# Block 0 of a fused graph network: the node table loaded tile by tile, the value weight apart from query and key weight, and an early activation table

## The chip, the cores and the metric

The kernel runs on one core of one Trainium2 chip. The metric is the device time of one execution in microseconds (us). Lower is better. The kernel before took 1347.97 us, the median of three runs (1346.82 to 1350.48).

## The reference

Four graph blocks are applied in turn to a table `x` of 625 nodes with 512 features, over 10000 edges (`src`, `dst`), each followed by `x = layernorm(x + block(x))`. Only block 0 begins with work that the change touches:

```
h = layer_norm(node_feature, ln1_g, ln1_b)
qkv = (h @ Wqkv + bqkv).reshape(N, 3, H, DH)
q = qkv[:, 0] * D ** (-0.5)
k = qkv[:, 1]
v = qkv[:, 2]
logits = jnp.einsum('ehd,ehd->eh', q[src], k[dst])
a = logits + dist_attn + path_attn
e = jnp.exp(a - mx[dst])          # mx, s: maximum and sum over each dst
sa = e / s[dst]
agg = jax.ops.segment_sum(v[src] * sa[:, :, None], dst, num_segments=N).reshape(N, D)
h1 = node_feature + agg @ Wo + bo
return h1 + gelu(layer_norm(h1, ln2_g, ln2_b) @ W1 + b1) @ W2 + b2
```

Here N is 625, D is 512, H is 8. Block 1 has four layers of sparse attention and a small network, whose layer norms are scaled and shifted by factors computed from one noise level per node. Block 2 is a small network with neighbours added, and block 3 is an eight-head attention over the edges. All of it stays.

## The kernel before

The program is written out by hand for each engine, and engines wait for each other by named semaphores. The 625 nodes are 5 tiles (NT) of 125 rows, and the 512 features are 4 tiles (FT) of 128. The 10000 edges are 20 groups of 4 chunks of 125. Everything is kept on the chip between blocks, except for some scratch tables.

SyncE (SP) issues every plain DMA, in the order in which the code lists them. It begins with the two index tables, then `x` in two DMAs (`node_transfer`, L441 to L444: rows 0 to 111 of all five tiles in one, rows 112 to 124 in the other), the table of column constants `cols`, the weight `WQKV` as one DMA of 3 MB, the row of value biases, the noise levels, small weights, bias rows and their picking matrix (BPICKF), and the edge attributes.

The start of block 0 runs so:

1. DVE turns the indices into floats and builds the one-hot rows of edge group 0 (`onehot_group`, L942 to L950: 8 comparisons for a group).
2. `norm` (L918 to L931) does the layer norm. For each tile DVE computes statistics (L925) and their aggregate (L927), POOL the inverse root (`powers`, L584 and L585), and DVE one pass later the scaled tile (L930). DVE waits for `ld_x` once, ahead of the first tile.
3. PE transposes each tile (`norm_columns`, L1585). The transposed tiles t0 to t3 are copied out of PSUM with gain and offset, the even ones by ACT (`tile_norm`, L664), the odd ones by DVE (L959).
4. PE makes V for all nodes (`all_rows`, L1523), and then for each 128 features Q and K (`query_key`, L1507), from one wait for `WQKV`.
5. Meanwhile DVE waits for the noise levels and bias rows, splits the biases, prepares the sine, builds one-hot groups 1 and 2 and adds the value bias to V (`row_bias`, L987). ACT takes the sine, whose result PE needs only late in this stretch.
6. V goes to a scratch table, and POOL gathers its rows for each edge (L600). PE counts edges per pair of nodes from one-hot rows (L1647), makes all scores (L1507), and these are gathered and used for the messages.

PSUM is handed out by a ring of four slots (`PsumRing`). The keys run t0 to t3, v0 to v2, q0, k0, q1, k1, q2, k2, hid, q3, k3, cond. The matmuls of a key wait until the one four places ahead is copied out: k0 waits for v0, q1 for v1, k1 for v2.

Semaphores for the layer norms are separate for each block in the kernel before (`var_ready`, `var_ready1`, `var_ready3`).

## Time and profile before

| What | Value |
|---|---|
| Median time of three runs | 1347.97 us |
| Span of the profiled execution | 1344.7 us |
| Busy in the span: PE, PE weight loads, DVE | 86%, 66%, 65% |
| Busy in the span: ACT, POOL | 34%, 20% |
| Mean granted TensorE clock | 0.924 of full speed |
| First statistics of block 0 start | 9.75 us |
| First matmul for V starts | 20.54 us |
| Last matmul of the run of Q, K and conditions ends | 76.2 us |

The profile has one execution. Its span goes from the first to the last instruction. The page gives no time of this execution outside of its span, so the table has the median of the timed runs beside it, which is 3.3 us longer than the span. In the timeline, a row gives the start, the time taken by the instructions merged in it, and in brackets how long the engine had been idle before and what released it. SPq rows are DMA issues, and a DMA lands later than it is issued. PEld rows are weight loads, which run beside the matmuls.
### The profile page before, as it was taken

To read this page: it belongs to the slowest core of one execution; us is meant where nothing else is said; L and a number is where in the kernel's file an instruction comes from. 1 tells how busy PE (TensorE), PEld (TensorE's weight loads), DVE (VectorE), ACT (ScalarE), POOL (GpSimd) and SP (SyncE) were. 2 spreads that over 40 slices of the span, in tenths; PEclk is the share of its full clock that TensorE was granted. 3 is DMA by queue.
4 is the path that set the end of the run, shared out by engine and by line. 5 is a ranking of instruction groups with operands and counts; after the bars stand their busy time and mean duration, and the time that the engine had idled before them with its cause. 6 is when DMAs were issued, how large, how long until landed. Compare 5 with 4: busy or idle time off the path is not lost.

```text
span 1344.7 us, 15018 instructions
## 1 busy us (share of the span) xinstructions
PE 1161.8 (86%) x5730; PEld 886.8 (66%) x5730; DVE 869.9 (65%) x1535; ACT 462.3 (34%) x683; POOL 266.3 (20%) x318
## 2 busy tenths in 40 slices
PE   5997736567888997899999999999999999879885
PEld 2654523334468975897779877798779877646553
DVE  6687745545654258567776667667766567955885
ACT  1111640000014432436235353246234442315783
POOL 1266238888500001000110001000100001110001
PEclk9988867788899998899999999999999999868898
DMA  6256993223151142020010301011011221100001
GB/s 183 67 151 175 271 255 69 52 46 71 14 163 56 33 132 103 7 100 27 32 63 1 102 25 64 32 63 64 22 42 32 102 62 33 39 0 1 1 1 38
DMA packets 47961, 93.95 MB, mean 70 GB/s; under 512 B 17258, under 2 KB 17658, under 8 KB 46476
## 3 DMA queue, kind: packets, MB, share of 16 engines
q1 hardware_dynamic: 27396, 71.77, 16.9%
q0 software_dynamic: 20480, 20.99, 6.7%
q8 instruction: 61, 1.00, 0.3%
q14 instruction: 24, 0.20, 0.0%
HBM read 74.65 MB, written 17.91 MB: 69 GB/s over the span
## 4 chain that ended last, share of the span: by engine, by line
PE 62%; DVE 14%; POOL 10%; ACT 5%; issue 4%; DMA 4%; SPq 0%; DVEq 0%; POOLq 0%; ACTq 0%
PE ps L1507 14%; PE ps L1560 14%; PE ps L1535 10%; POOL logit_ring L606 6%; PE ps L1540 5%; PE ps L1702 4%; PE ps L1594 4%; POOL arena L600 3%; PE ps L1673 2%; DMA logits_scratch<-arena 2%; PE ps L1523 2%; DVE arena L949 2%; ACT arena L804 1%; DVE arena L1456 1%; DVE weight_low L1194 1%
## 5 line engine op out<-in xcount | busy, mean ns | idle before, releaser
L1507 PE MATMUL ps<-arena 125*128 125x314 f32 (+5 forms) x820 | 227.7, 460 | 13.1 <-DVE neg_max L1063 8.9
L1507 PEld LDWEIGHTS ps<-arena 125*128 125x128 f32 (+5 forms) x820 | 143.7, 189 | 86.6 <-DVE neg_max L1063 14.3
L1673 PE MATMUL ps<-arena 125*125 125x512 f32 x192 | 119.4, 716 | 68.2 <-DVE arena L1092 68.2
L584 POOL TENSOR_TENSOR var_eps<-mean_var,ln_consts 125x1 f32<-125x1 f32 x65 | 14.2, 219 | 785.3 <-DVE mean_var L1210 565.1
L600 POOL DMA_INDIRECT arena<-value_scratch,src_idx x80 | 99.6, 1245 | 71.9 <-DMA logits_scratch<-arena 35.3
L606 POOL DMA_INDIRECT logit_ring<-logits_scratch,pair_idx x80 | 106.0, 1325 | 24.4 <-issue 24.4
L1594 PE MATMUL ps<-ident,arena 125*125 125x125 f32 x625 | 81.3, 284 | 16.1 <-ACT arena L880 7.7
L1594 PEld LDWEIGHTS ps<-ident,arena 125*125 125x125 f32 x625 | 76.0, 195 | 25.8 <-ACT arena L880 8.7
L1673 PEld LDWEIGHTS ps<-arena 125*125 125x125 f32 x192 | 32.7, 213 | 70.5 <-issue 70.0
L1674 PEld LDWEIGHTS ps<-arena 125*125 125x125 f32 x192 | 39.9, 208 | 54.7 <-issue 54.6
L1535 PE MATMUL ps<-input_high,weight_high 128*128 128x314 f32 x320 | 73.0, 309 | 2.7 <-DVE weight_low L1194 2.7
L804 ACT ACTIVATE arena<-arena,neg_max 125x628 f32<-125x628 f32 x80 | 64.7, 812 | 23.2 <-DVE neg_max L1314 23.2
L1535 PE MATMUL ps<-input_high,weight_low 128*128 128x314 f32 x320 | 72.4, 308 | 0.0
L1194 DVE TENSOR_TENSOR weight_low<-arena,weight_high 128x2048 fp32r<-128x2048 f32 x24 | 54.9, 2287 | 23.4 <-ACT weight_high L775 23.4
L785 ACT ACTIVATE input_high<-ps 128x500 fp32r<-128x500 f32 x40 | 23.6, 591 | 118.2 <-PE ps L1743 118.2
L714 ACT ACTIVATE arena<-edge_logits 125x32 f32<-125x32 f32 x20 | 4.6, 229 | 171.3 <-DVE edge_logits L1087 171.3
L1314 DVE CUSTOM_DVE_ANT_0 arena<-ps,arena 125x628 f32<-125x628 f32 x80 | 60.8, 807 | 3.5 <-PE ps L1507 2.9
L811 ACT ACTIVATE arena<-ps 125x625 f32<-125x625 f32 x48 | 33.2, 693 | 71.3 <-PE ps L1594 71.3
L1535 PEld LDWEIGHTS ps<-input_high,weight_high 128*128 128x128 f32 x320 | 53.6, 189 | 3.5 <-DVE weight_low L1194 3.5
L775 ACT ACTIVATE weight_high<-arena 128x2048 fp32r<-128x2048 f32 x24 | 45.7, 1906 | 25.9 <-DMA arena<-in_wk 25.9
L1087 DVE TENSOR_TENSOR edge_logits<-logit_ring,arena 125x32 f32<-125x32 f32 x20 | 3.7, 187 | 77.7 <-DMA logit_ring<-logits_scratch,pair_idx 77.7
L1092 DVE TENSOR_TENSOR arena<-arena 125x512 f32<-125x512 f32 x80 | 50.1, 688 | 5.9 <-ACT arena L714 5.9
(276 smaller groups left out, 2667.3 us busy)
## 6 DMA issues: line engine op xcount, KB each, us to landing
logits_scratch<-arena SPq DMA_DIRECT2D x5, 2187.5 KB
arena<-in_m_w SPq DMA_DIRECT2D x8, 1024.0 KB, 6.4
arena<-in_w_up SPq DMA_DIRECT2D x4, 1024.0 KB, 8.4
arena<-in_w_down SPq DMA_DIRECT2D x4, 1024.0 KB, 10.1
arena<-in_wq SPq DMA_DIRECT2D x4, 1024.0 KB, 5.2
arena<-in_wk SPq DMA_DIRECT2D x4, 1024.0 KB, 5.2
arena<-in_wv SPq DMA_DIRECT2D x4, 1024.0 KB, 5.2
arena<-in_wo SPq DMA_DIRECT2D x4, 1024.0 KB, 5.3
```

Source lines behind the costliest of these rows:

```text
L600: g.indirect_dma_start(VG[slot][:, u, :], None, v0_d, bass.IndirectOffsetOnAxis(ap=src_i[:, c:c + 1], axis=0)).then_inc(sig(landed[0]), 16)
L606: g.indirect_dma_start(lg_ring[:, group % 4, u * H0:(u + 1) * H0], None, logits_d, bass.IndirectOffsetOnAxis(ap=pair_i[:, c:c + 1], axis=0 ...
L804: a.activation(P[:, h % 2, t, :], P[:, h % 2, t, :], ACT.Exp, scale=-1.0, bias=negm[:, h % 2, t:t + 1], accum_out=psums[:, h % 2, t:t + 1] ...
L1194: v.tensor_tensor(WLOW[n][:, :, :], WEIGHT[n], WHIGH[n][:, :, :].bitcast(f32), ALU.subtract).then_inc(sig(name + "_low"), 1)
L1314: B.release(("s", i, h, t), v.tensor_tensor_reduce(out=halves(P[:, h % 2, t, :]), in0=B.halves(("s", i, h, t)), in1=halves(LC[:, t, :]), s ...
L1507: last = mm(out_view[:, place:place + HALF_W], w, r[:, lo:lo + HALF_W], start=n == 0, stop=n == len(pairs) - 1 and not open_end)
L1535: mm(r.view(key, 128)[:, place:place + HALF_W], w[:, c, part], x_high[:, c, lo:lo + HALF_W], start=c == 0 and w is high, stop=False)
L1540: last = mm(r.view(key, 128)[:, place:place + HALF_W], high[:, c, part], x_low[:, c, lo:lo + HALF_W], start=False, stop=c == FT - 1)
L1560: last = mm(r.view(key)[:, 512 * b:512 * b + 512], x_part[:, c, tile], w_part[:, c, :], start=bias is None and c == 0 and m == 0, stop=c = ...
L1594: last = nc.tensor.transpose(r.view(key)[:, 128 * t:128 * t + TILE], tile(t), ident[0:TILE, 0:TILE])
L1673: mm(ps[0:TILE, 512 * j:512 * j + 512], onehot, VG[slot][:, u, :], start=False, stop=True, skip_group_check=True)
L1702: last = mm(A.view(("down", pair_n))[:, 512 * b:512 * b + 512], x_part[:, c, tile], w_part[:, c, :], start=False, stop=f == FF0 - 1 and m ...
```

## The change

In the stream of SP, `x` goes first. Rows 112 to 124 of all tiles are one DMA, and rows 0 to 111 are five, one per tile. They signal three semaphores: `x_first` (the tail rows and tile 0), `x_second` (tiles 1 and 2) and `x_third` (tiles 3 and 4). Then come `cols` and the value part of `WQKV` (1 MB), after them the indices, the value bias row, and the query and key part (2 MB). DVE waits in `norm` for each tile's own semaphore, and the index conversion and one-hot group 0 stand behind the copies of t1 and t3. PE waits for the value part ahead of V and for the other part ahead of Q and K. ACT has one more activation of one element at its head, which needs nothing but a zeroed constant, and its first table load stands in front of that. The layer norms and row loads of all blocks share one set of semaphores, with counts that go on.

The diff; the parts left out rename semaphores in blocks 1 and 3 in the same way as those shown.

```diff
--- before.py
+++ after.py
@@ -343,6 +344,8 @@
             return BankPlan(ps, sig(name + "_filled"), [sig(f"{name}_evacuated{s}") for s in range(8)], keys)
 
         PAIRS = [(0, 1), (2, 3), (4,)]
+        X_PARTS = ("x_first", "x_second", "x_second", "x_third", "x_third")
+        LAYER_NORMS, BACK_NORMS = 3 * NT, (3 + 2 * LAYERS) * NT
         A = ring("front", [("t", k) for k in range(FT)] + [("v", n) for n in range(3)]
                  + [(n, k) for k in range(FT - 1) for n in "qk"]
                  + [("hid",), ("q", FT - 1), ("k", FT - 1), ("cond",)]
...
@@ -443,12 +446,15 @@
                 for part in (slice(0, 112), slice(112, TILE)):
                     sp.dma_start(dst[part], src[part]).then_inc(sig(name), 16)
 
+            load(X[112:TILE], rows_view(x)[112:TILE], "x_first")
+            for t in range(NT):
+                load(X[0:112, t, :], rows_view(x)[0:112, t, :], X_PARTS[t])
+            load(cols[:, :], cols_d, "cols")
+            load(WQKV[:, :, 2 * D:3 * D], feat_view(w_qkv)[:, :, 2 * D:3 * D], "w_v0")
             load(dst_i[:, :], dst_t, "idx")
             load(src_i[:, :], src_t, "idx")
-            node_transfer(X, rows_view(x), "ld_x")
-            load(cols[:, :], cols_d, "cols")
-            load(WQKV, feat_view(w_qkv), "wqkv")
-            load(ROWS[:, 0, :], rows0.partition_broadcast(TILE), "rows0")
+            load(ROWS[:, 0, :], rows0.partition_broadcast(TILE), "rows")
+            load(WQKV[:, :, 0:2 * D], feat_view(w_qkv)[:, :, 0:2 * D], "w_qk0")
             load(NOISE[:, 0:NODES], noise.rearrange("n o -> o n").partition_broadcast(2 * NFREQ), "noise")
             load(fw1[:, :], f_w1, "fw")
             load(fw2[:, :], f_w2, "fw")
...
@@ -640,13 +646,13 @@
             powers(front, pool_chain, NT)
             powers(front, pool_chain, 2 * NT)
             for n in range(2 * LAYERS):
-                powers((sig("var_ready1"), sig("rstd_ready1")), pool_chain, n * NT)
+                powers(front, pool_chain, LAYER_NORMS + n * NT)
             B.wait_filled(pool, ("m1", LAYERS - 1, FT - 1))
             g.tensor_copy(PICKG, ident[0:2 * H3, H3:2 * H3].unsqueeze(2).to_broadcast([2 * H3, H3, TILE])).then_inc(sig("pick_ready"), 1)
             for n in range(2):
-                powers((sig("var_ready3"), sig("rstd_ready3")), pool_chain, n * NT)
+                powers(front, pool_chain, BACK_NORMS + n * NT)
             for t in range(NT):
-                pool.wait_ge(sig("var_ready3"), 2 * NT + t + 1)
+                pool.wait_ge(sig("var_ready"), BACK_NORMS + 2 * NT + t + 1)
                 pool_chain(pool, g.tensor_tensor(vare[:, t:t + 1], mv[:, t, 1:2], lnc[:, 0:1], ALU.add))
                 pool_chain(pool, g.tensor_tensor(rstd[:, t:t + 1], vare[:, t:t + 1], lnc[:, 1:2], ALU.pow))
                 g.tensor_tensor(centre[:, t:t + 1], mv[:, t, 0:1], rstd[:, t:t + 1], ALU.mult).then_inc(sig("centre_ready"), 1)
...
@@ -669,6 +675,8 @@
                 A.wait_filled(act, ("k", k))
                 A.release(("k", k), a.activation(halves(KT0[:, k, :]), A.halves(("k", k), 128), ACT.Identity, bias=col("bk", k)))
 
+            act.wait_ge(sig("zeros_ready"), 1)
+            a.activation(warm[:, :], zero16[:, 0:1], ACT.Identity)
             act.wait_ge(sig("ld_cols"), 16)
             for k in range(0, FT, 2):
                 tile_norm(k, "ln1_g", "ln1_b", "t")
...
@@ -935,10 +943,6 @@
             v.memset(YT[:, :, NODES:W], 0.0)
             v.memset(NOISE[:, NODES:W], 0.0)
 
-            dve.wait_ge(sig("ld_idx"), 32)
-            v.tensor_copy(src_f[:, :], src_i[:, :])
-            dve_chain(dve, v.tensor_copy(dst_f[:, :], dst_i[:, :]))
-
             def onehot_group(group):
 
                 if group >= AHEAD:
...
@@ -949,16 +953,21 @@
                     last = v.tensor_scalar(OH16[:, 1, slot, :], iota16[0:TILE, :], src_f[:, c:c + 1], None, ALU.is_equal)
                 last.then_inc(sig("onehot_ready"), 1)
 
-            dve.wait_ge(sig("iota_ready"), 1)
-            onehot_group(0)
-            dve.wait_ge(sig("ld_x"), 32)
-            norm(front, 0, XN)
+            def tile_landed(t):
+                dve.wait_ge(sig("ld_" + X_PARTS[t]), 32)
+
+            norm(front, 0, XN, tile_landed)
             dve.wait_ge(sig("ld_cols"), 16)
             for k in range(1, FT, 2):
                 A.wait_filled(dve, ("t", k))
                 A.release(("t", k), v.tensor_scalar(tiled(YT[:, k, :]), A.blocks(("t", k), NT, 128),
                                                     col("ln1_g", k), col("ln1_b", k), ALU.mult, ALU.add))
 
+            dve.wait_ge(sig("ld_idx"), 32)
+            v.tensor_copy(src_f[:, :], src_i[:, :])
+            dve_chain(dve, v.tensor_copy(dst_f[:, :], dst_i[:, :]))
+            dve.wait_ge(sig("iota_ready"), 1)
+            onehot_group(0)
             dve.wait_ge(sig("ld_noise"), 16)
             v.memset(condT[STACK:CONTRACT, :], 1.0)
             dve.wait_ge(sig("ld_bias"), 32)
...
@@ -1138,7 +1147,7 @@
 
             up_low(0)
             up_low(1)
-            dve.wait_ge(sig("ld_x"), 64)
+            dve.wait_ge(sig("ld_x"), 32)
             norm(front, NT, XN, add_rows(A, "o"))
             for k in range(1, FT, 2):
                 A.wait_filled(dve, ("t2", k))
...
@@ -1596,7 +1604,7 @@
 
             pe.wait_ge(sig("ident_ready"), 1)
             norm_columns(A, ("t",), XN, "xn_ready", 0)
-            pe.wait_ge(sig("ld_wqkv"), 16)
+            pe.wait_ge(sig("ld_w_v0"), 16)
 
             all_rows(A, "v", YT, WQKV[:, :, 2 * D:3 * D], arrived=out_of_psum(A, "t"))
 
...
@@ -1604,6 +1612,7 @@
                 columns(A, ("q", k), lambda c: WQKV[:, c, 128 * k:128 * (k + 1)], YT)
                 columns(A, ("k", k), lambda c: WQKV[:, c, D + 128 * k:D + 128 * (k + 1)], YT)
 
+            pe.wait_ge(sig("ld_w_qk0"), 16)
             for k in range(FT - 1):
                 query_key(k)
             pe.wait_ge(sig("ld_fw"), 32)
```

SP, the head of its stream. First before (`in_x` is the node table, `in_w_qkv` the weight of 4 times 1536 columns):

```order
L439 DMA dst_idx<-in_dst_t 125x80
L439 DMA src_idx<-in_src_t 125x80
L444 DMA arena<-in_x 112x5x512
L444 DMA arena<-in_x 13x5x512
L439 DMA cols<-in_cols_d 128x99
L439 DMA arena<-in_w_qkv 128x4x1536
L439 DMA arena<-in_rows 125x512
L439 DMA arena<-in_noise 64x625
```

and now:

```order
L442 DMA arena<-in_x 13x5x512
L442 DMA arena<-in_x 112x512 x5
L442 DMA cols<-in_cols_d 128x99
L442 DMA arena<-in_w_qkv 128x4x512
L442 DMA dst_idx<-in_dst_t 125x80
L442 DMA src_idx<-in_src_t 125x80
L442 DMA arena<-in_rows 125x512
L442 DMA arena<-in_w_qkv 128x4x1024
L442 DMA arena<-in_noise 64x625
```

The node table is ahead of the indices and in six pieces, and the weight is in two pieces with the indices and the bias row between them.

DVE, from its head (`iota_row` with an index is a one-hot comparison, BN_STATS and BN_AGGR are the statistics of one tile). First before, with the head, and behind the dots the end of one-hot group 0:

```order
L939 CAST src_f<-src_idx 125x80 [waits ld_idx]
L940 CAST dst_f<-dst_idx 125x80
L948 TENSOR_SCALAR arena<-iota_row,dst_f 125x628 [waits iota_ready,dve_chain]
L949 TENSOR_SCALAR arena<-iota_row,src_f 125x628
...
L948 TENSOR_SCALAR arena<-iota_row,dst_f 125x628
L949 TENSOR_SCALAR arena<-iota_row,src_f 125x628
L925 BN_STATS bn_stats<-arena 125x6 [waits ld_x]
L927 BN_AGGR mean_var<-bn_stats 125x2 [waits dve_chain]
L925 BN_STATS bn_stats<-arena 125x6
```

and now, with the head, and behind the dots the copies of t1 and t3 and what follows them:

```order
L933 BN_STATS bn_stats<-arena 125x6 [waits ld_x_first]
L935 BN_AGGR mean_var<-bn_stats 125x2 [waits dve_chain]
L933 BN_STATS bn_stats<-arena 125x6 [waits ld_x_second]
L935 BN_AGGR mean_var<-bn_stats 125x2 [waits dve_chain]
L938 TENSOR_SCALAR arena<-arena,mean_var,rstd 125x512 [waits rstd_ready]
...
L963 TENSOR_SCALAR arena<-ps,cols 128x625 [waits front_filled,ld_cols]
L963 TENSOR_SCALAR arena<-ps,cols 128x625 [waits front_filled]
L967 CAST src_f<-src_idx 125x80 [waits ld_idx]
L968 CAST dst_f<-dst_idx 125x80
L952 TENSOR_SCALAR arena<-iota_row,dst_f 125x628 [waits iota_ready,dve_chain]
```

The statistics of tile 0 are now the first thing that waits for a load, and every tile waits for its own semaphore. The casts and the eight comparisons moved behind the two copies out of PSUM.

ACT, from its head (L664 before and L670 after are the copies of t0 and t2 out of PSUM). Before:

```order
L664 ACT_TABLE_LOAD
L664 ACTIVATE arena<-ps,cols 128x625 x2
L676 ACT_TABLE_LOAD
L676 ACTIVATE arena<-arena 64x628
L670 ACTIVATE arena<-ps,cols 128x628 x3
```

and now:

```order
L679 ACT_TABLE_LOAD
L679 ACTIVATE warm<-zero 1x1
L670 ACTIVATE arena<-ps,cols 128x625 x2
L684 ACT_TABLE_LOAD
L684 ACTIVATE arena<-arena 64x628
```

The table load stands ahead of a one-element activation, and no longer directly ahead of the copy of t0. The number of table loads in this piece is the same.

## Rows read from the trace of the kernel before

**Rows 1.** The chain that ended last, first 85 us: start us, us, what

```profile
1.86 7.87 DMA arena<-in_x
9.75 0.70 DVE bn_stats L925
10.51 0.09 issue
...
17.07 0.56 DVE arena L930
...
17.67 0.48 PE ps L1585
...
18.23 1.28 ACT L664
19.52 0.88 ACT arena L664
...
20.54 19.17 PE ps L1523 x40
39.71 36.47 PE ps L1507 x136
...
79.02 2.31 PE ps L1647 x8
...
81.61 0.38 DVE arena L948
```

**Rows 2.** Timeline of the SP queue: start us, us, issue, xcount

```profile
0.72 0.38 SPq L439 DMA_DIRECT2D dst_idx<-in_dst_t  x1
1.16 0.28 SPq L439 DMA_DIRECT2D src_idx<-in_src_t  x1
1.49 0.85 SPq L444 DMA_DIRECT2D arena<-in_x  x2
...
2.79 0.64 SPq L439 DMA_DIRECT2D arena<-in_w_qkv  x1
...
7.72 0.34 SPq L439 DMA_DIRECT2D arena<-in_attr_b  x1
8.10 12.35 SPq L439 DMA_DIRECT2D c_w<-in_c_w  x2
...
40.54 0.85 SPq L444 DMA_DIRECT2D value_scratch<-arena  x2
```

**Rows 3.** Timeline of DVE: start us, us, instruction, idle before it and its releaser

```profile
3.05 0.20 DVE L939 CAST src_f<-src_idx 125x80 f32<-125x80 int32 x1 [2.17 <-DMA src_idx<-in_src_t]
...
5.45 0.38 DVE L949 TENSOR_SCALAR arena<-iota_row,src_f 125x628 bf16<-125x628 f16 x1
...
10.69 0.66 DVE L925 BATCH_NORM_STATS2 bn_stats<-arena 125x6 f32<-125x512 f32 x1
...
13.55 0.69 DVE L925 BATCH_NORM_STATS2 bn_stats<-arena 125x6 f32<-125x512 f32 x1
...
18.47 1.76 DVE L959 TENSOR_SCALAR arena<-ps,cols 128x625 f32<-128x625 f32 x2 [0.85 <-PE ps L1585]
21.49 0.58 DVE L963 MEMSET cond_parts<- 4x628 bf16 x1 [1.26 <-DMA arena<-in_noise]
22.68 0.87 DVE L965 CAST arena<-arena 33x1375 bf16<-33x1375 f32 x1 [0.60 <-DMA arena<-in_bias_pick]
...
34.34 1.21 DVE L987 TENSOR_TENSOR arena<-ps,arena 125x1024 f32<-125x1024 f32 x1
...
37.81 1.21 DVE L987 TENSOR_TENSOR arena<-ps,arena 125x1024 f32<-125x1024 f32 x1
39.75 0.69 DVE L987 TENSOR_TENSOR arena<-ps,arena 125x512 f32<-125x512 f32 x1 [0.74 <-PE ps L1523]
43.98 0.87 DVE L999 TENSOR_SCALAR arena<-ps,cols 128x628 f32<-128x628 f32 x1 [3.54 <-PE ps L1507]
```

**Rows 4.** DMA issues up to 60 us: size of each, us to landing

```profile
arena<-in_w_qkv SPq DMA_DIRECT2D x1, 3072.0 KB, 14.8
arena<-in_x SPq DMA_DIRECT2D x1, 1120.0 KB
...
arena<-in_x SPq DMA_DIRECT2D x1, 130.0 KB
```

**Rows 5.** DMA issues of the whole execution, from the page's part 6

```profile
arena<-in_wv SPq DMA_DIRECT2D x4, 1024.0 KB, 5.2
```

**Rows 6.** Timeline of weight loads, 21 to 25 us

```profile
23.23 0.33 PEld L1523 LDWEIGHTS ps<-arena 128*125 128x125 f32 x1 [0.52 <-issue]
24.09 0.20 PEld L1523 LDWEIGHTS ps<-arena 128*125 128x125 f32 x1 [0.52 <-issue]
24.53 0.19 PEld L1523 LDWEIGHTS ps<-arena 128*125 128x125 f32 x1 [0.24 <-issue]
```

**Rows 7.** Timeline of PE, the first transposes

```profile
12.42 1.06 PE L1585 MATMUL ps<-ident,arena 125*128 125x125 f32 x4 [12.42 <-DVE arena L930]
```

**Rows 8.** Timeline of POOL, 50 to 80 us

```profile
55.05 0.38 POOL L591 PARTITION_ALL_REDUCE attr_max<-attr_max  x1 [38.02 <-DVE attr_max L1010]
...
58.30 1.62 POOL L600 DMA_INDIRECT arena<-value_scratch,src_idx  x1 [0.24 <-issue]
```

**Rows 9.** Stretches: us, busy of five engines, PEclk, DMA share, GB/s

```profile
20.00:22.00 2.00, 1.46 (x2) 0.82 (x3) 0.74 (x2) 1.98 (x3) 0.00 (x0) 1.00 0.49 143
...
44.00:48.00 4.00, 4.00 (x16) 2.84 (x15) 1.21 (x3) 0.00 (x0) 0.00 (x0) 1.00 0.38 120
48.00:52.00 4.00, 4.00 (x17) 2.85 (x16) 0.00 (x0) 0.78 (x1) 0.00 (x0) 1.00 0.00 0
```

**Rows 10.** Timeline of POOL, 0 to 20 us: the zeroed constant

```profile
0.72 0.52 POOL L570 MEMSET zero<- 1x512 bf16 x1 [0.29 <-POOLq L2017]
```

More of the change, by code:

```diff
@@ L502, in load_row @@
             def load_row(layer):
-                load(ROWS[:, 0, :], rows1[layer, :].partition_broadcast(TILE), "row0")
+                load(ROWS[:, 0, :], rows1[layer, :].partition_broadcast(TILE), "rows")
             def load_raw(layer):
@@ L538, in _ @@
                 else:
-                    load(ROWS[:, 0, :], wb3.partition_broadcast(TILE), "rows3")
+                    load(ROWS[:, 0, :], wb3.partition_broadcast(TILE), "rows")
                 B.wait_filled(sp, ("s", i, 3, NT - 1))
@@ L1387, in _ @@
                     mid_norm(i + 1, 1, "m2", i)
[L1389 removed]
             dve.wait_ge(sig("ld_c2"), 32)
             make_log_counts(C2, "lc2_half")
[L1392 removed]
+            dve.wait_ge(sig("ld_rows"), 16 * (LAYERS + 2))
             dve.wait_ge(sig("ld_c"), 64)
```

19 lines of the change are left out of this document (9 added, 10 removed).

## The prediction, as it stood before the changed kernel was run

> **What bounds the kernel now.** I read the chain of waits first, since it says which engine's work the end hangs on. The reader is to see in it [rows 1] that the first 82 us are one chain. It begins with the landing of `x` (7.87 us up to 9.75), goes through the layer norm of five tiles to 17.63, the last transposes, ACT's table load (1.28) and its copy of t0 (0.88), and from 20.54 on it is PE without a gap: V for 19.17 us, Q, K and the small condition matmuls for 36.47, then the edge counts, whose first group frees DVE at 81.61. So whatever moves the start of V forward moves all of this, if nothing else becomes late. The change touches only this head of the program; the renamed semaphores in the later blocks keep the same waits between the same instructions, and I give them nothing.
>
> Next I read the queue that issues the loads [rows 2] and what DVE waits for [rows 3]. DVE idles 2.17 us for the indices, builds one-hot group 0, and idles again until `x` lands. After the copies of t1 and t3 it idles 1.26 us for the noise levels and 0.60 for the bias rows, and from there to the bias of V it works through. These last waits do not belong to the chain, but they decide when V's slots are freed.
>
> **Part 1, `x` by tiles and ahead of the indices.** Three numbers are needed. First, the fixed part of a load: the second index table is issued at 1.16 and used at 3.05, so 1.9 us with 39 KB in it [rows 2, 3]. Second, the rate of `x`: 1250 KB [rows 4], issued from 1.49, used at 9.75; less 1.9 that is 6.36 us, or 5.1 us for 1000 KB. Third, the place in the queue: `x` is now the first issue, at 0.72 instead of 1.49.
>
> The second tile matters, as the tiles then follow by DVE's own pace. Up to and with `x_second` 130 + 3 x 224 = 802 KB must land: 0.72 + 1.9 + 4.1 = 6.7 us. The statistics of the second tile started at 10.69 [rows 3], so they come 4.0 us earlier. I check the two neighbours. Tile 0 needs 354 KB: 0.72 + 1.9 + 1.8 = 4.4, and 0.94 of DVE work (9.75 to 10.69) brings it to 5.4, ahead of 6.7. All of `x` is down by 0.72 + 1.9 + 6.4 = 9.0, and the fourth tile's statistics would start at 13.55 - 4.0 = 9.6, so the third semaphore is covered by 0.6 us. DVE passes four more waits; the gaps ahead of a waiting instruction in this chain are 0.09 us at most [rows 1], and before most tiles DVE has none to spare, so I take off 0.1 in all. Part 1 gives 3.9 us.
>
> Its bounds: if the pieces land no sooner than the whole, the gain is only that of the earlier issue, 1.49 - 0.72 = 0.8 us. At the other end, if `x` moved at the pace of the weight (3072 KB between 9.75 and 2.79 + 14.8 = 17.6 [rows 2, 4], 2.6 us for 1000 KB), the second tile would be there at 0.72 + 1.9 + 2.1 = 4.7, but tile 0 (0.9 us at that pace, so at 3.5) and its 0.94 of work come first, so 4.7 stands: gain 6.0. The middle value is that of the row for the same table, and I take it.
>
> Here a rule of the Trainium skill speaks against the change. DMA: Bandwidth & Descriptors (section Anatomy of one DMA) gives a fixed cost of about 2.0 us for each DMA, and its section Bandwidth advises transfers of 1 MiB and more; these are 130 and 224 KB. The trace agrees on the size of the fixed part (1.9 us). By the page's formula, an estimate, the whole table would take 2.0 + 2.9 = 4.9 us, where the trace has 8.26 from issue to use, so the measured pace stands. Whether the fixed parts of neighbours add up is the rival at the end.
>
> **Part 2, the table load.** ACT sits idle for 18.23 us, then loads for 1.28 us in front of the copy of t0, which goes on directly behind it at 19.52 [rows 1]. The new one-element activation waits only for a POOL constant that is there at 1.24 us [rows 10], so the load is over long before the transposes. Gain 1.28 us, nearly sure. Its bound below is 0, if the table were loaded again ahead of the copy, against which the new order of ACT stands. ScalarE: Activation LUTs (section What ACT_TABLE_LOAD costs) has a drain of about 1.38 us with each switch, 2.66 in all, and by it the gain would be 2.7. The trace has no such gap at 19.52, and I stay with the row.
>
> **Part 3, one-hot group 0 moved.** It now stands between DVE's copies (18.47 + 1.76 = 20.23 before, 5.1 earlier after) and the wait for the noise levels, which are behind nearly the same bytes as before and land near 21.4. Two casts and eight comparisons took from 3.05 to 5.83 [rows 3], so 2.8 us; they end at about 17.9 and hide in that wait, with 3.5 us left. The indices have landed by then: they are queued behind `x`, `cols` and the value part, and the next part has that down by 12.3 to 14.2. Cost 0. Without this cover, every us that it ran over would be a us on the bias of V.
>
> **Part 4, the weight in two.** The value part is the next big transfer behind `x`, which is down at 9.0. The same shape and size took 5.2 us from issue to landing elsewhere [rows 5], less 1.9 is 3.3: it is there at 12.3. PE wants it at 15.4. Even at the pace of `x` it takes 5.2, so 14.2. The other 2 MB and the row of biases have until V ends, 34.6. Cost 0 and gain 0: `WQKV` was down at 17.6, before PE's 20.54, so the wait that this part shortens was not the last one. It only keeps the weight from becoming the last one now that V starts early.
>
> **What is late next.** V starts at 20.54 - 3.9 - 1.28 = 15.4, 5.2 us earlier, and ends at 34.6. q0 takes 4.3 us (39.71 to 43.98 [rows 3]), to 38.9. Then k0 needs the slot of v0, which DVE frees at 34.34 + 1.21 = 35.55, on a path that starts at the bias rows' landing and is not moved. Slack 3.3 us. q1 is due at 43.2 and its slot is free at 39.0, k1 at 47.5 and 40.4. So these do not hold PE. V's scratch store is issued after 40.44 before [rows 2] and some 0.7 us earlier now, since v2's wait of 0.74 for PE is gone; its traffic was over by 48 [rows 9], and POOL does not gather from it before 58.3 - 5.2 = 53.1, as it has the maxima to do first [rows 8]. The rest hangs on PE's matmuls and moves with them.
>
> **The clock.** The column of the granted clock says 1.00 at 20 to 22 us [rows 9], but the weight loads of V come every 0.86 us until 24.09 and every 0.43 from there [rows 6]: this is 1.2 GHz first and then 2.4. So V ran 3.55 us at the low level, which costs 1.8 us. With an earlier start this piece may differ. If the transposes already carried PE over, 1.8 are gained. If the low level lasts as long as from the first transposes [rows 7] to the rise, 24.09 - 12.42 = 11.7 us, it costs 4.1 more. I take no difference.
>
> **Sum.** 3.9 + 1.3 = 5.2 us, less about 0.1 for small gaps: 5.1. On the profile's own span that is 1344.7 - 5.1 = 1339.6. The median is 3.3 us longer than the span, with what lies around it, so 1347.97 - 5.1 = 1342.9 us.
>
> **The rivals.**
> - The clock rises later: gain between 1.0 and about 3.9, time 1344.1 to 1347. For it, PE was busy with transposes for six us before V and still started low. Against it, before was no different in this. It could also rise earlier (1341).
> - The tiles land together: the SP queue serves its transfers side by side, and the second tile comes with the last. Gain 0.8 + 1.3 = 2.1, so 1345.9. For it, I see no landing of a part of `x` in the trace; against it, the indices landed well ahead of `x`.
> - The bias rows come late. SP was held at 8.10 for 12.35 us with 14 issues behind it [rows 2], so its queue can be full, and there are five more issues ahead of these loads. If they land 5 us later, v0's slot costs 5 - 3.3 = 1.7: 1344.6.
> - Slower: the fixed parts of neighbouring DMAs add up. Each of six pieces then pays 1.9 us, and `x` is down at 0.72 + 11.4 + 6.4 = 18.5, where the fourth tile's statistics want it by 13.55. That is 5.0 later, less 1.3 for the table: 3.7 slower, 1351.7. It turns to a loss when the last piece lands later than 14.8. Against it stand the indices: two DMAs, 0.44 us apart in issue, both down within 2.4 us of the first. This is the Trainium skill's rule above taken as a chain.
> - That nothing changes at all would need V to wait for something else at 20.54; no row shows one.
>
> **How the numbers follow.** About 0.3% (4.0 us) is what a measurement of this kernel can tell from no change. The forecast has 0.62, with a range of its own from 1341.7 to 1344.3, of which 0.03 lies within 0.3%. The early clock has 0.05, the late clock 0.13, tiles together 0.09, late bias rows 0.05, slower 0.06. Faster: 0.59 + 0.05 = 0.64. Within: 0.03 + 0.13 + 0.09 + 0.05 = 0.30. Slower 0.06. The range runs from 1340.8, which takes in the early clock, to 1346.1, which takes in the tiles together and half of the late clock, and leaves out some 0.15.
>
> **What would show it.** In the profile of the changed kernel: the second statistics of DVE start near 6.7 (part 1; above 9 says tiles together), four more waits without idle time for tiles 3 and 4; the copy of t0 starts right behind the last transposes with no table load between (part 2); V's first matmul near 15.4, released by ACT's copy and not by the weight (part 4); one-hot group 0 over before the noise wait (part 3); k0 without a wait for DVE; weight loads every 0.86 us for some 3.5 us. The first count group would free DVE near 76.4. The prediction is wrong if PE has a gap between V and the counts, or if the 5 us at 76 are given back later.

## The result and the profile after

The changed kernel took 1342.49 us (median of 7 runs, 1339.1 to 1344.66) beside 1348.5 for the kernel before on the same chips. The ratio is 0.9941, with a 95% interval from 0.9923 to 0.996. It is faster by 0.6%. On the 1347.97 us of the three runs shown ahead, that ratio is 1340.0 us and a gain of 8.0 us (5.4 to 10.4), where 5.1 us had been forecast, with 1340.8 as the low end. The ratio is not the quotient of the two medians, which is 0.9955, or 6.0 us; 6.0 lies inside the interval. So the direction and the path through the head came out, and the gain is larger than forecast, by 0.9 us in the medians and by 2.9 in the ratio. Later the same kernel was timed again beside the kernel before on another chip: 1344.17 against 1350.65 us, ratio 0.9948 (0.9929 to 0.9967). There the medians are 6.5 us apart.

The profiled execution took 1339.1 us with a span of 1337.3, so 1.8 us lie around the span. The busy shares are nearly the same, at 87, 66, 65, 35 and 20% for PE, weight loads, DVE, ACT and POOL, and the mean granted clock is 0.922.

First the chain of waits of the changed kernel, as in [rows 1]:

```profile
2.05 3.93 DMA arena<-in_x
...
6.00 0.70 DVE bn_stats L933
...
12.86 0.48 PE ps L1593
...
13.43 0.88 ACT arena L670
...
14.45 18.67 PE ps L1531 x40
33.12 36.47 PE ps L1515 x136
...
69.61 0.79 ACT arena L692
...
75.47 2.31 PE ps L1656 x8
```

Against [rows 1], V's first matmul moved from 20.54 to 14.45 us. The start of the condition copy moved from 76.2 to 69.61, so 6.6 us. The table load is gone from between the last transposes and the copy of t0. At the end of the fence the chain goes on through PE's edge counts, where it went through DVE's comparisons before. Both run side by side there, and in the second trace of this kernel DVE's stand in the chain again.

DVE's timeline, as in [rows 3]:

```profile
4.59 0.69 DVE L933 BATCH_NORM_STATS2 bn_stats<-arena 125x6 f32<-125x512 f32 x1 [3.71 <-DMA arena<-in_x]
...
6.00 0.69 DVE L933 BATCH_NORM_STATS2 bn_stats<-arena 125x6 f32<-125x512 f32 x1 [0.39 <-DMA arena<-in_x]
...
8.73 0.69 DVE L933 BATCH_NORM_STATS2 bn_stats<-arena 125x6 f32<-125x512 f32 x1
...
23.15 0.58 DVE L972 MEMSET cond_parts<- 4x628 bf16 x1 [5.05 <-DMA arena<-in_noise]
...
35.51 1.21 DVE L996 TENSOR_TENSOR arena<-ps,arena 125x1024 f32<-125x1024 f32 x1
```

The second statistics start at 6.00 (10.69 before). The fourth, at 8.73, have no idle time before them, so the third semaphore was covered. The wait for the noise levels ends at 23.15, not at 21.49, and takes 5.05 us.

The queue of SP, and ACT, as in [rows 2] and [rows 1]:

```profile
0.72 2.70 SPq L442 DMA_DIRECT2D arena<-in_x  x6
...
6.69 1.94 SPq L442 DMA_DIRECT2D arena<-in_noise  x1
```

```profile
0.72 1.28 ACT L679 ACT_TABLE_LOAD   x1 [0.72 <-PEq L2026]
2.02 0.20 ACT L679 ACTIVATE warm<-zero 1x1 f32<-1x1 bf16 x1
13.43 1.64 ACT L670 ACTIVATE arena<-ps,cols 128x625 f32<-128x625 f32 x2 [11.21 <-PE ps L1593]
```

The noise load is issued at 6.69 instead of 4.07, and that issue takes 1.94 us. The table is loaded at 0.72, and the copies of t0 and t2 follow the transposes directly.

The weight loads of V, as in [rows 6]:

```profile
16.29 0.33 PEld L1531 LDWEIGHTS ps<-arena 128*125 128x125 f32 x1 [0.52 <-issue]
17.08 0.19 PEld L1531 LDWEIGHTS ps<-arena 128*125 128x125 f32 x1 [0.46 <-issue]
17.51 0.19 PEld L1531 LDWEIGHTS ps<-arena 128*125 128x125 f32 x1 [0.24 <-issue]
```

The spacing goes from 0.86 to 0.43 us at about 17.1, 2.6 us after V's start. It was 3.55 us before. This length changes from execution to execution: in a second trace of the changed kernel (below) the loads come every 0.86 us until 20.75, which is 5.3 us after V's start. The column of the granted clock stands at 1.00 in all of this stretch, as in [rows 9], so the level is read here from the spacing.

### The profile page after: what moved, and what is told of

Read it like the earlier page. It is cut to its first block, busy times and chain, and to the rows that moved or that the text cites. A ratio compares the mean times of both kernels' runs of the same rounds, so it can differ in the third digit from the quotient of the medians.

```text
span 1337.3 us, 15025 instructions
## 1 busy us (share of the span) xinstructions
PE 1160.8 (87%) x5730; PEld 884.3 (66%) x5730; DVE 869.3 (65%) x1535; ACT 462.5 (35%) x684; POOL 268.6 (20%) x318
## 4 chain that ended last, share of the span: by engine, by line
PE 67%; POOL 10%; DVE 10%; ACT 5%; issue 4%; DMA 4%; SPq 0%; DVEq 0%; POOLq 0%; ACTq 0%
PE ps L1515 16%; PE ps L1568 14%; PE ps L1543 10%; POOL logit_ring L612 6%; PE ps L1548 5%; PE ps L1602 4%; PE ps L1711 4%; POOL arena L606 3%; PE ps L1656 3%; PE ps L1682 2%; DMA logits_scratch<-arena 2%; PE ps L1531 2%; ACT arena L888 1%; ACT arena L812 1%; DVE weight_low L1203 1%
## 5 line engine op out<-in xcount | busy, mean ns | idle before, releaser
L1682 PE MATMUL ps<-arena 125*125 125x512 f32 x192 | 119.2, 714 | 70.7 <-DVE arena L1101 70.7
L1602 PE MATMUL ps<-ident,arena 125*125 125x125 f32 x625 | 80.5, 283 | 15.5 <-ACT arena L888 8.7
```

Of the source, the lines that this page charges most:

```text
L1602: last = nc.tensor.transpose(r.view(key)[:, 128 * t:128 * t + TILE], tile(t), ident[0:TILE, 0:TILE])
L1682: mm(ps[0:TILE, 512 * j:512 * j + 512], onehot, VG[slot][:, u, :], start=False, stop=True, skip_group_check=True)
```

## The experiments

Eighteen runs follow: fourteen new kernels, the best of them twice, the kernel with the names alone, and both kernels again. Where a difference was under 2 us, the time of a kernel does not resolve it, as single executions of one kernel lie up to 9 us apart (1344.98 to 1354.05 in one set). There I read the trace.

**1. Names alone, and both kernels a second time.** This group was meant to find where the gain beyond 5.1 us comes from. The first edit is the kernel before with nothing but the shared semaphores:

```diff
-                powers((sig("var_ready1"), sig("rstd_ready1")), pool_chain, n * NT)
+                powers(front, pool_chain, LAYER_NORMS + n * NT)
```

> The kernel before with nothing but the renamed semaphores: one set for the layer norms and the row loads of all blocks, counts going on. Theory H (the gain is the head's, 4.2 to 6.6 us in two traces, and the first three runs of the kernel before were its faster ones): same as before, ratio 0.999 to 1.001. Rival N (the names bring 1 to 2 us of their own, behind the head or outside the span): ratio 0.9985 or less, 1348 us or less where before has 1350.

Measured: 1349.84 us beside 1349.27, ratio 1.0004 (0.999 to 1.0019). The names bring nothing.

> The kernel before itself, for a second trace. Theory H: V starts at 20.2 to 20.8 us, the conditions are done at 75.5 to 77.5, the end scatters by 2 to 3 us with the clock, and its ratio is 1 within its interval. Rival: its conditions are done at 77.5 or later, so that the first trace was an early one and the head's gain is larger than 5.1.

Measured: ratio 1.0003 (0.9987 to 1.002), 1349.94 us. The kernel before again, from its chain of waits:

```profile
1.87 9.01 DMA arena<-in_x
...
21.69 19.09 PE ps L1523 x40
...
77.27 0.79 ACT arena L684
```

and the same of the kernel with the names alone, which has the old loads and the old table too:

```profile
1.87 9.81 DMA arena<-in_x
...
22.49 20.17 PE ps L1525 x40
```

`x` lands 1.2 and 2.0 us later than in [rows 1], V starts 1.2 and 2.0 us later, and the rest follows: V starts 9.85 us behind the second statistics in all three. The conditions at 77.27 lie inside the range that I had given for the theory (75.5 to 77.5), but V's start at 21.69 lies outside of it. The kernel of part 3 that has only the early table has the same old loads, and its second statistics start here:

```profile
10.59 0.66 DVE L928 BATCH_NORM_STATS2 bn_stats<-arena 125x6 f32<-125x512 f32 x1
```

So the four traces with the old loads have 10.59, 10.69, 11.84 and 12.64 us, and the first trace of the kernel before was one of the two early ones.

> The changed kernel itself, for its time beside these and for a second trace. Theory (behind the conditions nothing differs between the two kernels, and what differs in the traces is scatter): conditions done 69.6 to 70.7, and from there on its distances to the trace of the changed kernel wander by 1 to 2 us to either side, as those between before and changed did (from 6.6 us at the conditions to 4.4 at 256 us and 7.5 at the end). Ratio to before 0.994 to 0.996, that is 5 to 7.5 us. Rival (a gain of its own behind the conditions): its end lies as far from the kernel before as the first trace's.

Measured: ratio 0.9948 (0.9929 to 0.9967). Its chain of waits:

```profile
2.05 4.98 DMA arena<-in_x
...
15.49 20.01 PE ps L1531 x40
35.51 36.47 PE ps L1515 x136
72.00 0.79 ACT arena L692
```

The conditions were done at 72.0 us, outside of the 69.6 to 70.7 that I had expected. The second statistics start at 7.05 us here instead of 6.00, and V takes 20.01 us instead of 18.67. So the first trace of the changed kernel was an early one too. Behind the head, the distance between these two traces wandered from 2.4 us at the conditions between about -1 and 3.3 and was 2.5 at the end. I read that as scatter and no second gain: between the second traces of both kernels, from two chips, the shift is 5.3 us at the conditions (77.27 to 72.0) and 5.9 at the end (spans of 1345.7 and 1339.8). One trace does not show by its end what the head gained: that of the kernel in part 4 has its conditions at 71.96, 4.2 us earlier than the first trace of the kernel before (76.2), and a span only 0.8 us shorter (1343.9 and 1344.7).

The landing goes with the chip as well. With the changed loads of `x`, the second statistics start at 6.06 and 6.23 us on one chip, at 6.56 on a second, at 6.97 and 7.05 on a third and at 6.87, 6.97, 7.05 and 7.15 on a fourth. With the old loads it is 10.59 on the first of these and 11.84 and 12.64 on the second.

**2. Where `x` comes from sooner.** Three kernels load the same bytes ahead of everything, and differ in how.

```diff
-            load(X[112:TILE], rows_view(x)[112:TILE], "x_first")
-            for t in range(NT):
-                load(X[0:112, t, :], rows_view(x)[0:112, t, :], X_PARTS[t])
+            node_transfer(X, rows_view(x), "ld_x_first")
```

> The changed kernel with x as two DMAs for all tiles (as before), still first in the queue, and one wait ahead of tile 0. Theory (tiles are what gains, the place in the queue gives its issue time): first statistics at 9.75 - 0.77 = 9.0 us, the second at 9.9, V at 18.4 us, 3.9 us later than in the changed kernel, with two fewer microseconds of issue ahead of the weight. Rival (x lands sooner once it is ahead of the indices, as the indices load few of the DMA engines): first statistics at 8.2 or earlier and V at 17.6.

Measured: 1346.37 us, ratio 0.9977 (0.9961 to 0.9993). Both theories missed: the first statistics start at 9.83 us, although `x` was the first issue. On the same chip the old order has 9.65 (the kernel with only the early table), so the place in the queue by itself brought nothing, and V's 19.34 us is what the table alone gives (19.16). Here are its stretches from 5 us on (length; PE, weight loads, DVE, ACT and POOL busy; clock, DMA share, GB/s) and DVE's first wait, and the same for the two kernels that follow:

```profile
5.00:7.00 2.00, 0.00 (x0) 0.00 (x0) 0.00 (x0) 0.00 (x0) 0.00 (x0) 1.00 1.08 255
7.00:9.00 2.00, 0.00 (x0) 0.00 (x0) 0.00 (x0) 0.00 (x0) 0.00 (x0) 1.00 1.13 144
...
9.83 0.69 DVE L931 BATCH_NORM_STATS2 bn_stats<-arena 125x6 f32<-125x512 f32 x1 [8.95 <-DMA arena<-in_x]
```

```diff
+            for t in range(NT):
+                load(X[0:112, t, :], rows_view(x)[0:112, t, :], "x_first")
```

> The changed kernel with the same six DMAs of x, but one semaphore and one wait for all of them ahead of tile 0. With x as two DMAs, first in the queue, the first statistics started at 9.83 us, no sooner than before. Theory T (the six pieces by tile carry x faster than the two): x is all down by 8.0, first statistics at 8.0, V at 8.0 + 7.1 + 0.9 + 0.1 + 0.6 = near 16.6. Theory W (the pieces carry x no faster, what gains is only the wait by parts): first statistics at 9.0 or later, V at 17.6 or later.

Measured: 1345.02 us, ratio 0.9948 (0.9929 to 0.9968), first statistics at 7.42:

```profile
5.00:7.00 2.00, 0.00 (x0) 0.00 (x0) 0.00 (x0) 0.00 (x0) 0.00 (x0) 1.00 1.10 299
...
7.42 0.69 DVE L933 BATCH_NORM_STATS2 bn_stats<-arena 125x6 f32<-125x512 f32 x1 [6.54 <-DMA arena<-in_x]
```

```diff
+            for lo, hi in ((0, 32), (32, 64), (64, 80), (80, 96), (96, 112)):
+                load(X[lo:hi], rows_view(x)[lo:hi], "x_first")
```

> As the kernel with six DMAs and one wait, but the 112 rows are cut into five DMAs by rows (32, 32, 16, 16, 16 rows of all five tiles) instead of by tile. If the number of pieces is what carries x faster: first statistics at 8.0, as with tiles. If it is that one tile's rows lie side by side in memory: first statistics at 9.8, as with two DMAs.

Measured: 1348.87 us, ratio 0.9991 (0.9975 to 1.0008), first statistics at 10.47:

```profile
5.00:7.00 2.00, 0.00 (x0) 0.00 (x0) 0.00 (x0) 0.00 (x0) 0.00 (x0) 1.00 1.10 178
7.00:9.00 2.00, 0.00 (x0) 0.00 (x0) 0.00 (x0) 0.00 (x0) 0.00 (x0) 1.00 1.08 133
...
10.47 0.69 DVE L933 BATCH_NORM_STATS2 bn_stats<-arena 125x6 f32<-125x512 f32 x1 [9.60 <-DMA arena<-in_x]
```

Theory T holds: cut by tile, `x` is down 2.4 us sooner than in two DMAs (7.42 and 9.83). It is not the number of pieces, as six by rows are 3.0 us later than six by tile. These are one trace each, and the kernel with two DMAs ran on another chip; but the times of the other two, from one chip, agree: 1345.02 and 1348.87 us. Between 5 and 7 us the DMA engines are equally busy (1.08, 1.10 and 1.10), but move 255, 299 and 178 GB/s, and from 7 to 9 us the strided kernels, whose `x` is still on its way, have 144 and 133 GB/s (1.13 and 1.08 busy). These columns count every transfer, and the weight is in the queue behind `x`. So what the tile brings is the order of its rows: each of its DMAs reads 112 rows that lie side by side, where the others take from each node position five rows 250 KB apart and write them to one partition. Which of the two sides, reading or writing, is slow was not told apart. The pieces by rows also span 32 or 16 partitions each, but the single one of 112 is slow as well. V starts at 16.93 with tiles and one wait, and at 15.49 with a wait by parts on the same chip (14.45 in the first trace), so the parts are worth 1.4 us or more.

**3. The table.**

```diff
-            a.activation(warm[:, :], zero16[:, 0:1], ACT.Identity)
```

> The changed kernel without the one-element activation, so that ScalarE's first table is loaded in front of the copy of t0 again. Theory (the head is one chain and the table is 1.28 us of it): V's first matmul starts at 14.45 + 1.28 = 15.7 us, the time is 1.3 us above the changed kernel. Rival (the changed kernel's weight or DVE's copy of t1 is nearly as late as ACT's copy): V starts before 15.2.

Measured: ratio 0.9955 (0.9941 to 0.997), V at 15.95. Its second statistics start at 6.23, so V comes 9.72 us behind them; in the changed kernel 14.45 - 6.00 = 8.45. The difference is 1.27 us. The time (1343.41 us) does not resolve it.

> The kernel before with the one-element activation at ACT's head and nothing else. Theory: V's first matmul at 20.54 - 1.28 = 19.3 us, as the whole weight is down at 17.6; time 1.3 us less than before. Rival (the whole weight is the next late thing): V at 20.54, no gain.

Measured: ratio 0.9989 (0.9974 to 1.0004), V at 19.16, and 8.57 us behind the second statistics where it was 9.85. Again 1.28 us, alone as well as with the rest. This interval contains no change, so the trace has to tell it.

**4. The weight in one piece.**

```diff
-            load(WQKV[:, :, 2 * D:3 * D], feat_view(w_qkv)[:, :, 2 * D:3 * D], "w_v0")
+            load(WQKV, feat_view(w_qkv), "w_v0")
```

> The changed kernel with WQKV as one DMA of 3 MB at the place of its value part. Theory (by the prediction's own numbers the whole weight needs 7.9 us behind x): it is down at about 16.5, so V starts near 16.6 instead of 14.45, released by the weight, and about 2 us of the gain are lost. Rival (the weight is no later than ACT's copy): V at 14.45.

Measured: 1345.58 us, ratio 0.9969 (0.9958 to 0.998). PE's timeline:

```profile
12.91 1.09 PE L1592 MATMUL ps<-ident,arena 125*128 125x125 f32 x4 [0.16 <-DVE arena L937]
16.21 14.10 PE L1530 MATMUL ps<-arena 128*125 128x512 f32 x28 [2.21 <-DMA arena<-in_w_qkv]
```

The whole weight is down at 16.2 us, and PE idles 2.21 us for it. In the changed kernel PE idles 0.50 us at this place for ACT's copy, so the whole weight costs 1.7 us. The cut is needed for that part of the gain from `x`. That it carries nothing by itself is argued from the kernel before, where the whole weight was down at 17.6 and wanted at 20.54; no run has it alone.

**5. The clock, with zeros.** Three kernels put 14 bf16 matmuls of zeros ahead of the transposes, from a tile that has one partition. The first has these alone:

```diff
+            for n in range(14):
+                mm(ps[0:TILE, 3584:4096], zero16[:, 0:TILE], zero16[:, :], start=True, stop=True)
```

> The changed kernel with 14 bf16 matmuls of zeros (512 columns each) on PE ahead of the transposes, from 1.3 us on. Theory A (before the transposes PE was idle, and transposes by themselves do not raise the clock): the zeros raise it before 7.6 us, the transposes take about half of 1.09 us for four, but the clock may fall again during them; if it holds, V's loads come every 0.43 us from the start and V takes 17.1 us instead of 18.67, and k0 then waits for v0's slot, which DVE frees at 36.65. Theory B (what was done before V has no part in it): V begins at the low level as in the changed kernel and its 18.67 us stay.

Measured: ratio 0.9943 (0.9924 to 0.9963), PE's timeline:

```profile
1.29 6.23 PE L1607 MATMUL ps<-zero 1*125 1x512 bf16 x14 [1.29 <-POOL zero L576]
8.57 1.06 PE L1593 MATMUL ps<-ident,arena 125*128 125x125 f32 x4 [1.05 <-DVE arena L938]
...
15.41 19.84 PE L1531 MATMUL ps<-arena 128*125 128x512 f32 x40 [0.50 <-ACT arena L670]
```

The zeros come every 0.43 us to the end, so at the low level. The ones of part 7, matmuls of the same length, halve their spacing while they run: with ones ahead alone the last six weight loads take 1.24 us, about 0.21 each. Four transposes take 1.06 to 1.10 us as in the changed kernel, and V 19.84 us, within what it takes there (18.67 and 20.01). The clock's column says 1.00 here too. Theory B holds for zeros.

> As the kernel with 14 matmuls of zeros ahead of the transposes, and two more of 384 columns behind the transposes of each of the first four tiles. Theory A: the clock holds up to V, whose loads come every 0.43 us from 14.2 us on; V ends near 31.2 instead of 33.12, and q0 near 35.5, where k0 waits for v0's slot until 36.65. So 0.8 us or less is kept at the count stage. Theory B: no difference, V 18.67 us.

Measured: ratio 0.9954 (0.9937 to 0.9971). No change of the clock, although PE has no gap from the first transposes to the last, and at the low level the zeros between the transposes take 0.90 us for each tile, so V starts at 17.62 instead of about 15.5.

> Both of the two: zeros ahead of and between the transposes, and noise and bias loads ahead of the query and key weight. Theory: V ends near 31.2, no slot is waited for, the conditions are done at 67.7, 1.9 us sooner than in the changed kernel, and the time is 1.9 us less than its own. Rival: the clock falls again or does not rise, 69.6 as before.

Measured: ratio 0.9937 (0.9919 to 0.9955). V starts at 17.73, takes 20.04 us, and the conditions are done at 74.27; the theory fell in its first part, as above.

**6. The loads behind the slot of v0.**

```diff
+            load(NOISE[:, 0:NODES], noise.rearrange("n o -> o n").partition_broadcast(2 * NFREQ), "noise")
             ...
             load(WQKV[:, :, 0:2 * D], feat_view(w_qkv)[:, :, 0:2 * D], "w_qk0")
```

> The changed kernel with the loads of noise levels, small weights, bias rows and their picking matrix ahead of the query and key part of the weight. Theory (that load is what DVE idles 5.05 us for, and v0's slot had only 0.7 us to spare): the noise wait of DVE ends at 18.0 (without idle time) or at most 1 us later, the slot of v0 is free about 4.5 us sooner, near 32 to 33 as V's first two tiles are filled long before, and V to conditions on PE do not change (V at 14.45, conditions done at 69.6). Time as the changed kernel. Rival (PE did wait for a slot somewhere): the conditions are done sooner than 69.3.

Measured: ratio 0.995 (0.9933 to 0.9968). The noise wait ends at 19.16 us without idle time for a load, and v0's slot is free at 32.6 where it was 36.7. V starts at 15.31 and takes 19.34, the conditions are done at 71.15, all explained by the second statistics at 6.87 and the clock. PE did not wait for a slot in the changed kernel.

**7. The clock, with ones over 125 partitions.** The same places, other data, and the noise loads ahead:

```diff
+            for n in range(14):
+                mm(ps[0:TILE, 3584:4096], OH16[:, 0, 0, 0:TILE], OH16[:, 0, 0, 0:512], start=True, stop=True)
```

> The changed kernel with 14 matmuls of ones over 125 partitions and 512 columns (bf16) ahead of the transposes, two of 384 columns behind each of the first four tiles, and the noise and bias loads ahead of the query and key weight. With zeros on one partition the clock stayed low for 6.2 us of busy PE. Theory R (the number of rows in use, or the data, is what counted): the ones come every 0.43 us at first and every 0.22 before 7.6 us, the transposes take less than 0.7 us for four, and V runs at the high level from its first matmul, in 17.1 us; conditions done 1.5 to 2 us sooner after V's start, near 68 us, time 1.5 us or more under the changed kernel. Theory N (PE's work before V has no part in it): loads of V every 0.86 us at its start, V later by 2 us as with zeros.

Measured: 1340.3 us, ratio 0.9924 (0.9899 to 0.9949). PE's timeline:

```profile
1.44 5.52 PE L1612 MATMUL ps<-arena 125*125 125x512 bf16 x14 [1.44 <-DVE arena L943]
8.57 0.62 PE L1594 MATMUL ps<-ident,arena 125*128 125x125 f32 x4 [1.61 <-DVE arena L938]
9.03 0.49 PE L1601 MATMUL ps<-arena 125*125 125x384 bf16 x2
...
15.27 17.40 PE L1532 MATMUL ps<-arena 128*125 128x512 f32 x40 [0.80 <-ACT arena L670]
```

Theory R holds. The transposes take 0.62 to 0.65 us for four and V 17.40, at the high level from its start. The conditions were done at 69.17 with the second statistics as late as 6.97; with those at 7.05 the changed kernel had 72.0. Of these 2.8 us, 2.6 are V's (17.40 and 20.01). Rows in use and data were changed together, so which of the two it is stays open.

> The kernel with wide ones on PE ahead of and between the transposes, but with noise and bias loads behind the query and key weight again, as in the changed kernel. Theory S (v0's slot has 1 us or less to spare in the changed kernel, and V is now 2 us shorter): V ends at 32.7, q0 at 37.0, and k0 waits for DVE's bias on V until its end near 37 to 38, so PE has a gap of 0 to 1.2 us there. Rival: no gap, the conditions are done as early as with the loads ahead.

Measured: 1341.79 us, ratio 0.9937 (0.9914 to 0.996). PE's timeline:

```profile
32.10 4.40 PE L1516 MATMUL ps<-arena 128*128 128x314 f32 x16
37.74 12.44 PE L1516 MATMUL ps<-arena 128*128 128x314 f32 x46 [1.24 <-DVE arena L997]
```

PE ends q0 at 36.5 and idles 1.24 us for DVE's bias on V. Theory S holds, just past the upper end of its range. This is the cost when V becomes shorter and the loads stay behind.

> The kernel with wide ones and noise ahead, and in it tiles 1 and 2 of x with a semaphore each. Theory: tile 1 is down 0.7 us before tile 2 (224 KB at 3.3 us for 1000 KB), so the second statistics start 0.7 us sooner, near 6.2, V at 14.5 and the conditions are done near 68.5; 0.7 us less than with the shared semaphore. Rival (the landing of one is as late as that of the other): second statistics at 6.9 still.

Measured: 1338.51 us, ratio 0.9919 (0.9898 to 0.994). The second statistics start at 5.32, at DVE's own pace, where I had expected 6.2. V starts at 14.21, and the conditions are done at 68.11. Tile 1 was down by 5.3 at the latest and DVE waited for tile 2 until 7.07, so 1.7 us or more lay between the two landings, and the pace of 0.7 us for a tile was wrong.

> The kernel with wide ones, noise ahead and a semaphore each for tiles 1 and 2, but the ones only ahead of the transposes and none between. If what keeps the high level up to V is the ones between: the transposes begin at the high level, V's loads come every 0.86 us for some stretch again, V takes 18.5 to 20 us, and the time is 1 to 2 us more than with them. If the ones ahead are enough: V takes 17.4 us and the time is the same.

Measured: 1342.2 us, ratio 0.995 (0.9933 to 0.9968). PE's timeline and three stretches of this kernel (the clock is the third number from the right):

```profile
9.85 0.65 PE L1594 MATMUL ps<-ident,arena 125*128 125x125 f32 x4 [0.72 <-DVE arena L938]
11.21 1.02 PE L1594 MATMUL ps<-ident,arena 125*128 125x125 f32 x4 [0.72 <-DVE arena L938]
...
14.06 19.44 PE L1532 MATMUL ps<-arena 128*125 128x512 f32 x40 [0.49 <-ACT arena L670]
...
9.00:11.00 2.00, 0.78 (x6) 0.42 (x4) 1.71 (x6) 0.00 (x0) 1.25 (x4) 1.00 1.29 246
12.00:14.00 2.00, 1.33 (x6) 0.71 (x4) 1.15 (x2) 0.96 (x2) 0.00 (x0) 0.50 1.06 249
...
19.00:21.00 2.00, 2.00 (x6) 0.86 (x5) 1.93 (x4) 0.00 (x0) 0.00 (x0) 1.00 0.70 186
```

The transposes up to 11 us still ran at the high level (0.65 us for four), the last two sets took 1.02 and 1.09, and the granted clock is 0.50 from 12 to 14 us and 1.00 again from 19 to 21. Here the column and the lengths agree. V took 19.44 us. So ones ahead are not enough; those between keep it.

> The fastest kernel so far again (wide ones ahead and between, noise ahead, a semaphore each for tiles 1 and 2), on the same chip as the one with ones ahead alone. Expected: second statistics at 5.3 to 6.3 us, V in 17.4 us, conditions done 68.1 to 69.2, ratio to before 0.991 to 0.993.

Measured: 1337.52 us, ratio 0.9914 (0.9897 to 0.9931), on the same chip as the one above. DVE's statistics and the chain:

```profile
4.58 0.69 DVE L933 BATCH_NORM_STATS2 bn_stats<-arena 125x6 f32<-125x512 f32 x1 [3.17 <-DMA arena<-in_x]
...
5.51 0.66 DVE L933 BATCH_NORM_STATS2 bn_stats<-arena 125x6 f32<-125x512 f32 x1
...
13.95 17.40 PE ps L1532 x40
...
67.84 0.79 ACT arena L692
```

The ones between are worth 2.0 us of V here (17.40 and 19.44) and 2.1 at the conditions. The medians are 4.7 us apart (1342.2 and 1337.52), where 1 to 2 had been expected; what the rest is stays open. This version has the lowest ratios, 0.9914 and 0.9919 in two sets beside 0.9941 and 0.9948 for the changed kernel. No set has both, and their intervals overlap, but its conditions are done at 67.84 and 68.11 us where the changed kernel has 69.61 and 72.0.

## Why the prediction was wrong in size

**The start of the chain.** This is the step that failed: the term of 3.9 us for `x` in part 1 was too small. The sum put the second statistics at 6.7 us, and the ten traces with shared tiles 1 and 2 have 6.00 to 7.15, with a mean of 6.69. But it took them from 10.69, the one row of the kernel before, as if the landing of `x` stood fast. That row is 10.59, 10.69, 11.84 and 12.64 in the four traces with the old loads, with a mean of 11.44. So the term measures 4.75 us between the means, 4.7 in the first pair of traces, and where one chip has both, 4.4 on one and 5.7 on another. With the 1.28 of the table the head moved by 6.0 us where the sum had 5.2, and by 6.6 in V's start between the three traces of the old head (20.54, 21.69 and 22.49) and the two of the changed kernel (14.45 and 15.49). That is the 6.0 and 6.5 us between the medians. What more the ratio of 0.9941 holds, 8.0 us against 6.0, was found in no stretch and lies inside its interval; it stays open whether it is scatter. The bound of 6.0 for this term held.

That the new side came out at 6.7 is in part luck. By the same pace of 5.1 us for 1000 KB all of `x` was to be down at 9.0, and cut by tile it was down at 7.42 (part 2 of the experiments), since that pace is that of the strided rows. The pace of the pieces by tile over the whole table, an estimate from 7.42, is (7.42 - 0.72 - 1.9) / 1.25 = 3.8 us for 1000 KB, which puts the second semaphore at 5.7 and not at 6.7. The pieces do not land evenly either: tile 1 was down by 5.3 and tile 2 at 7.07 (part 7).

**The time around the span.** The prediction set the profile beside the median of three and took the difference, 3.3 us, for what lies around the span. It is 1.8 us in the changed kernel's profiled execution (1339.1 and 1337.3) and in the second one of the kernel before (1347.5 and 1345.7). So the profile shown was an execution of about 1346.5 us, of a kernel whose medians in the later sets are 1348.5 to 1350.65, and 2 to 4 us quicker than these. The sum did not use the 3.3, as it takes 5.1 off the median, so this cost the forecast nothing. It was a sign that the profile was of a quick execution; that the early landing made it quick is not shown.

**The table.** 1.28 us forecast, 1.27 and 1.28 measured. ScalarE: Activation LUTs in the Trainium skill (section What ACT_TABLE_LOAD costs) has the same 1.28 for the load and a drain beside it, 2.7 in all. The drain shows in no trace here, and the measurement decides.

**One-hot group 0.** It was over at 18.1 us, in a wait that lasted to 23.15. It cost nothing, as forecast.

**The weight in two.** Right: the whole weight behind `x` would be down at 9.0 + 7.9 = 16.9 by the prediction's pace and was at 16.2, and with the value part apart PE waited for ACT and not for the weight.

**What is late next.** The slack of v0's slot was given as 3.3 us and was 0.7 in the first trace: q0 ends at 33.12 + 4.3 = 37.4 and the slot is free at 35.51 + 1.21 = 36.7. In the second it was 1.6 (39.8 and 38.2). The prediction had DVE's path to this slot as not moved, at 35.55. The rival of the late bias rows came true in its first half: DVE's noise wait ended 1.7 and 3.2 us later than in [rows 3]. That it cost nothing is luck: with V at 17.40 us the same order of loads cost PE 1.24 us (part 7).

**The clock.** Forecast as no difference: V took 18.67 and 20.01 us where it was 19.17, 19.09 and 20.17. Right within this scatter; the low level lasted 2.6 and 5.3 us of V where the one row had 3.55.

**The rivals.** The tiles did not land together, and the fixed parts of the six DMAs did not add up. The rule in DMA: Bandwidth & Descriptors of the Trainium skill (section Bandwidth) is to batch DMAs to 1 MiB and more. The page has it, and the fixed cost that the prediction takes from its section Anatomy of one DMA, from DMAs that GpSimd issues, and SyncE issues these. The measurements here go the other way: 224 KB pieces brought the table down at 7.42 us, and one of 1120 KB with its rest at 9.83. The size does not decide it, as pieces of 160 and 320 KB by rows needed until 10.47.

## What to carry to other kernels

Cut a table that the first work needs by what is contiguous in memory, and give each piece its own semaphore; then put whatever engine waits next under the same question. Where a sum starts at the landing of one transfer, take that landing from more than one execution, and compare spans with spans, not a span with a median. Before an edit shortens a chain, note the slack of what runs beside it: here 3.3 us on paper were 0.7 in the trace.

## What the runs showed of the hardware

Two ways to load the same bytes, in the same number of pieces, differ by 3.0 us for 1250 KB with the DMA engines equally busy (299 and 178 GB/s between 5 and 7 us), by which rows a piece takes. The same loads, in the same order, let the first work start at 9.65 to 11.70 us in four traces. Of TensorE's clock: 6.2 us of matmuls of zeros from one partition left it at the low level, 1.2 GHz, while after matmuls of ones over 125 partitions for 5.5 us the transposes ran at 2.4 GHz. It fell again during transposes with gaps between them, and stayed up when the gaps held such matmuls. V then took 17.40 us in four traces, and 18.54 to 20.17 in all others. Whether the data or the 125 partitions make the difference was not told apart.
